# Centring and rectifying the rows of a feed-forward pass on ScalarE instead of VectorE, in a graph kernel for one Trainium2 core

## The chip, the cores and the metric

The kernel runs on one core of a Trainium2 chip. The core has a matrix engine (TensorE, PE in the tables; its weight loads are listed apart as PEld), three engines for element-wise work (VectorE or DVE, ScalarE or ACT, GpSimd or POOL), an engine that issues most transfers (SyncE or SP), and 16 DMA engines. Each compute engine takes its own instructions in program order and is held back only by semaphores. The metric is the time of one execution on the device in microseconds: 7522.6 us before the change, the median of three runs (7522.34 to 7525.95).

## The reference, cut to what matters

Two graph networks run one after the other over 100,000 rows of 128 features. The first has two attention layers over edges. The second ends in the part that this case is about: for every row a normalisation, a rectification, the addition of what the edges brought, a second normalisation and a feed-forward network.

```python
h = jnp.maximum(_layernorm(x, axis=-1), 0.0)      # input of the second network
...
y = x + z                                         # x is h above; z: sums over edges, gated
h2 = _layernorm(y, ln2_g, ln2_b)
ffn = jax.nn.gelu(h2 @ ffn_w1.T + ffn_b1, approximate=False) @ ffn_w2.T + ffn_b2
y2 = y + ffn
g = jnp.mean(y2, axis=0, keepdims=True)
s = jax.nn.sigmoid(jax.nn.relu(g @ se_w1.T + se_b1) @ se_w2.T + se_b2)
return y2 * s
```

The rectified normalisation is worked out in two steps: `max(x - mean, 0)` first, and the multiplication by the reciprocal root of the variance later, which may be done in this order because the root is positive.

## The kernel before, in words

The program has five parts, one behind the other: a preparing pass over all rows, two graph attention layers, the edge attention of the second network, the feed-forward pass (`ffn_pass`), and a last pass that scales all rows. Only `ffn_pass` is touched.

`ffn_pass` goes over 196 groups (`NG`) of 512 rows; a group lies as 128 partitions by `J = 4` rows of 128 features. Every engine has its own program, written as short functions with a lag each, and `run_steps` puts them in order: in step n a function with lag L works on group n - L, and within a step the functions stand in the order of the list. Steps 0 to 11 or so are written out, then a loop takes four steps per turn (45 turns on VectorE), and the rest is written out again. The lists are:

- SyncE: `load` (lag 0: rows X of `tab_x`, and Z of `tab_z`), `store` (6).
- VectorE: `scale` (2), `add_ffn` (5), `centre` (1), `take` (0).
- GpSimd: `rsqrt2` (1), `rsqrt1` (0), `add_rows` (6).
- TensorE: `down` (4), `turn` (2), `up` (3), `turn_back` (4).
- ScalarE: `down_bias` (4), `affine` (2), `gelu` (3).

A group passes through them like this. `take` (lines 1123 and 85 to 95) gets mean and variance of the rows of X. GpSimd's `rsqrt1` (line 1093) makes the reciprocal root. `centre` subtracts the mean and rectifies, in place in X, four instructions (line 1132); then it multiplies by the root and adds Z, giving Y (line 1136), and takes the statistics of Y (line 1139 and lines 85 to 95 again). `rsqrt2` (line 1097) makes the second root. In the next step `scale` (line 1149) normalises Y to HN; `turn` (line 1169) transposes HN into the accumulator pT; ScalarE's `affine` (line 1203) evicts it to hT with the layer's gain and offset. `up` (line 1176) multiplies by the first weight in four chunks pH, `gelu` (line 1209) evicts each, `down` (line 1182) multiplies by the second weight, `down_bias` (line 1214) evicts, `turn_back` (line 1189) transposes back, and `add_ffn` (line 1155) adds the result to Y. `add_rows` (line 1107) keeps a running sum for the last pass.

X, Z, Y, O and the statistics have four buffers (`SLOTS`), HN, hT, fT and GT have two, each accumulator one. `centre_steps` counts the instructions of `centre`, 3J + 7 per group; with it GpSimd's `rsqrt2`, VectorE's `take` and SyncE's `load` know that a group's `centre` is done. `take_steps` does the same for `take`.

Of the kernel before, what the change touches and what calls it, by code (L numbers as in the profile page):

```python
# [16 lines left out]
ACT = mybir.ActivationFunctionType  # L17
AX = mybir.AxisListType

P = 128  # L20
J = 4
# [3 lines left out]
SLOTS = 4  # L25
# [15 lines left out]
def run_steps(eng, count, stages, unroll=SLOTS):  # L41


    deepest = max(lag for lag, _ in stages)
    head = -(-deepest // unroll) * unroll + unroll
    turns = max(0, (count - 1 - head) // unroll)

    def straight(n):
        for lag, fn in stages:
            m = n - lag  # L50
            if 0 <= m < count:
                fn(Step(m, m // SLOTS, m // unroll, m, unroll, m == count - 1))

    if turns == 0:
        for n in range(count + deepest):
            straight(n)
        return
    for n in range(head):
        straight(n)
    with eng.Fori(0, turns) as i:  # L60
        for u in range(unroll):
            for lag, fn in stages:
                off = head + u - lag
                fn(Step(i * unroll + off, i * (unroll // SLOTS) + off // SLOTS, i + off // unroll, off, unroll, False))
    for n in range(head + turns * unroll, count + deepest):
        straight(n)
# [7 lines left out]
def need(eng, sem, value):  # L74

    if not (isinstance(value, int) and value <= 0):
        eng.wait_ge(sem, value)


def moments(v, c, bn, mean, vpe, tmp, sign=1.0, eps=None):  # L80

    m0, q0, m1, q1 = bn[:, :, 1], bn[:, :, 2], bn[:, :, 4], bn[:, :, 5]
    c.put(v.tensor_tensor(tmp[:, 0], m0, m1, ALU.add))
    c.put(v.tensor_tensor(tmp[:, 1], m0, m1, ALU.subtract))
    c.put(v.tensor_tensor(tmp[:, 2], q0, q1, ALU.add))
    c.sync()
    c.put(v.tensor_scalar(mean, tmp[:, 0], 0.5 * sign, None, ALU.mult))
    c.put(v.tensor_tensor(tmp[:, 1], tmp[:, 1], tmp[:, 1], ALU.mult))  # L90
    c.sync()
    c.put(v.scalar_tensor_tensor(tmp[:, 2], tmp[:, 1], P / 4.0, tmp[:, 2], ALU.mult, ALU.add))
    c.sync()
    if eps is None:
        c.put(v.tensor_scalar(vpe, tmp[:, 2], 1.0 / P, EPS, ALU.mult, ALU.add))  # L95
    else:
        c.put(v.scalar_tensor_tensor(vpe, tmp[:, 2], 1.0 / P, eps, ALU.mult, ALU.add))
# [541 lines left out]
def edge_attention(nc, k):  # L639
# [8 lines left out]
    K_TAKE = R + 7  # L648
    K_CENTRE = R + 8
    K_SCALE = 7  # L650
# [5 lines left out]
    with ExitStack() as ctx, ExitStack() as blocks:  # L656
# [191 lines left out]
        def _(act):  # L848
# [31 lines left out]
            def roots(st):  # L880

                act.wait_ge(centre_steps, (st.m + 1) * K_CENTRE)
                need(act, h_ready, st.m - 7)
# [42 lines left out]
        def _(v):  # L926
# [35 lines left out]
            def centre(st):  # L962
                s = st.slot
                v.wait_ge(u_ready, st.m + 1)
                need(v, centre_steps, st.m * K_CENTRE)
                c = cc.at(st.m * K_CENTRE)
                c.put(v.tensor_scalar(eps2[:, :], V[:, st.wslot, 0], EPS, None, ALU.mult))
# [3 lines left out]
                moments(v, c, bnu, mu[:, st.wslot], V[:, st.wslot, 1], tmpu, eps=eps2[:, :])  # L971
                assert c.n == K_CENTRE

# [64 lines left out]
def ffn_pass(nc, k):  # L1038

    N, NG = k.N, k.NG  # L1040
    K_TAKE = J + 7
    K_CENTRE = 3 * J + 7
    K_SCALE = J
    used = []
    with ExitStack() as ctx, ExitStack() as blocks:
        def sb(name, shape, dt=F32):
            return ctx.enter_context(nc.sbuf_tensor("f_" + name, list(shape), dt))

        def sem(name):
            used.append(ctx.enter_context(nc.semaphore(name + "_f")))  # L1050
            return used[-1]

        X = sb("X", [P, SLOTS, J, P])
        Z, Y, O = (sb(n, [P, SLOTS, J, P]) for n in ("Z", "Y", "O"))
        bn = sb("bn", [P, 2, J, 6])
        tmpm = sb("tmpm", [P, 3, J])
        mean, vpe, mu, vu, r1, r2 = (sb(n, [P, SLOTS, J]) for n in ("mean", "vpe", "mu", "vu", "r1", "r2"))
        HN = sb("HN", [P, 2, J, P])
        total, tail = sb("total", [P, J, P]), sb("tail", [P, J, P])
        hT, fT = sb("hT", [P, 2, GROUP]), sb("fT", [P, 2, GROUP])  # L1060
# [3 lines left out]
        rows_in = [sem(f"rows_in{s}") for s in range(SLOTS)]  # L1064
        y2_out = [sem(f"y2_out{s}") for s in range(SLOTS)]
        (r1_in, r2_in, take_steps, centre_steps, scale_steps, y2_ready, tr_done, hT_ready, up_done, gelu_ready, down_done,
         fT_ready, back_done, sum_done, gsum_in, total_init, total_summed, tail_in) = (
            sem(n) for n in ("r1_in", "r2_in", "take_steps", "centre_steps", "scale_steps", "y2_ready", "tr_done", "hT_ready",
                             "up_done", "gelu_ready", "down_done", "fT_ready", "back_done", "sum_done", "gsum_in", "total_init", "total_summed", "tail_in"))
        block = blocks.enter_context(nc.Block())  # L1070

        @block.sync
        def _(sp):
            def load(st):
                need(sp, centre_steps, (st.m - 3) * K_CENTRE)
                sp.dma_start(X[:, st.slot], k.rows_of(k.x1_t, st)).then_inc(rows_in[st.slot], 16)
                sp.dma_start(Z[:, st.slot], k.rows_of(k.z_t[0:N, :], st)).then_inc(rows_in[st.slot], 16)
# [35 lines left out]
        @block.vector  # L1113
        def _(v):
            ct, cc, cs = (Chain(v, x) for x in (take_steps, centre_steps, scale_steps))

            def take(st):
                s, p = st.slot, st.slot % 2
                v.wait_ge(rows_in[s], 32 * (st.k + 1))
                need(v, centre_steps, (st.m - 1) * K_CENTRE)  # L1120
                c = ct.at(st.m * K_TAKE)
                for j in range(J):
                    c.put(v.bn_stats(bn[:, p, j], X[:, s, j]))
                c.sync()
                moments(v, c, bn[:, p], mean[:, s], vpe[:, s], tmpm)

            def centre(st):
                s, p = st.slot, st.slot % 2
                v.wait_ge(r1_in, st.m + 1)
                c = cc.at(st.m * K_CENTRE)  # L1130
                for j in range(J):
                    c.put(v.tensor_scalar(X[:, s, j], X[:, s, j], mean[:, s, j:j + 1], 0.0, ALU.subtract, ALU.max))
                c.sync()
                need(v, y2_ready, st.m - 3)
                for j in range(J):
                    c.put(v.scalar_tensor_tensor(Y[:, s, j], X[:, s, j], r1[:, s, j:j + 1], Z[:, s, j], ALU.mult, ALU.add))
                c.sync()
                for j in range(J):
                    c.put(v.bn_stats(bn[:, p, j], Y[:, s, j]))
                c.sync()  # L1140
                moments(v, c, bn[:, p], mu[:, s], vu[:, s], tmpm)

            def scale(st):
                s, p = st.slot, st.slot % 2
                v.wait_ge(r2_in, st.m + 1)
                need(v, tr_done, st.m - 1)
                c = cs.at(st.m * K_SCALE)
                for j in range(J):
                    c.put(v.tensor_scalar(HN[:, p, j], Y[:, s, j], mu[:, s, j:j + 1], r2[:, s, j:j + 1], ALU.subtract, ALU.mult))

            def add_ffn(st):
                v.wait_ge(back_done, st.m + 1)
                need(v, y2_out[st.slot], 16 * st.k)
                need(v, sum_done, st.m - 3)
                v.tensor_tensor(O[:, st.slot], Y[:, st.slot], pN[:, :].rearrange("p (j f) -> p j f", j=J), ALU.add).then_inc(y2_ready, 1)

            run_steps(v, NG, [(2, scale), (5, add_ffn), (1, centre), (0, take)])
            v.wait_ge(total_summed, 1)
            v.tensor_scalar(k.gsum[:, :], pG[:, 0:1], 1.0 / N, None, ALU.mult).then_inc(gsum_in, 1)
            v.wait_ge(gsum_in, 1)  # L1160
# [37 lines left out]
        @block.scalar  # L1198
        def _(act):
            def affine(st):  # L1200
                act.wait_ge(tr_done, st.m + 1)
                need(act, up_done, (st.m - 1) * 4)
                act.activation(hT[:, st.slot % 2], pT[:, :], ACT.Identity, bias=k.col["ln2_b"][:, :], scale=k.col["ln2_g"][:, :]).then_inc(hT_ready, 1)

            def gelu(st):
                need(act, down_done, st.m - 1)
                for c in range(4):
                    act.wait_ge(up_done, st.m * 4 + c + 1)
                    act.activation(GT[:, st.slot % 2, c], pH[c][:, :], ACT.Gelu, bias=k.fb1[:, c:c + 1]).then_inc(gelu_ready, 1)  # L1209

            def down_bias(st):
                act.wait_ge(down_done, st.m + 1)
                need(act, back_done, st.m - 1)
                act.activation(fT[:, st.slot % 2], pF[:, :], ACT.Identity, bias=k.col["ffn_b2"][:, :]).then_inc(fT_ready, 1)  # L1214

            run_steps(act, NG, [(4, down_bias), (2, affine), (3, gelu)])

        blocks.close()
        clear_semaphores(nc, used)
# [596 lines left out]
```

## Time and profile before

| what | value |
|---|---|
| median of three runs | 7522.6 us |
| profiled execution | 7517.46 us |
| its span, first to last instruction | 7515.6 us |
| feed-forward pass, about | 5500 to 7125 us of the span |
| busy over the span: TensorE, VectorE, GpSimd, ScalarE | 79%, 73%, 59%, 40% |

The shares over the whole span mix five passes with different limits, so only rows of the pass itself tell something about it. Busy times are sums of recorded instructions; the ends of TensorE's instructions are modelled, and a weight load overlaps the products before it. In the rows an arrow `<-` stands between what is written and what is read, "x4" is the number of instructions merged into one row, and what stands in brackets at a row's end is the idle time of that engine just before the row, with what ended it.

### The profile page before, as it was taken

To read this page: it belongs to the slowest core of one execution; us is meant where nothing else is said; L and a number is where in the kernel's file an instruction comes from. 1 tells how busy PE (TensorE), PEld (TensorE's weight loads), DVE (VectorE), ACT (ScalarE), POOL (GpSimd) and SP (SyncE) were. 2 spreads that over 40 slices of the span, in tenths; PEclk is the share of its full clock that TensorE was granted. 3 is DMA by queue.
4 is the path that set the end of the run, shared out by engine and by line. 5 is a ranking of instruction groups with operands and counts; after the bars stand their busy time and mean duration, and the time that the engine had idled before them with its cause. 6 is when DMAs were issued, how large, how long until landed. Compare 5 with 4: busy or idle time off the path is not lost. (4 is left out here: it accounts for less than half of the span.)

```text
span 7515.6 us, 122032 instructions
## 1 busy us (share of the span) xinstructions
PE 5913.5 (79%) x25323; PEld 4217.4 (56%) x25323; DVE 5494.7 (73%) x22338; ACT 3011.6 (40%) x6787; POOL 4438.8 (59%) x3625
## 2 busy tenths in 40 slices
PE   6999777777777769899993777777869999999800
PEld 3555566666666657777773666666634444444400
DVE  7999344444444458878776888888879999999876
ACT  4666211111111122222223877777835555555400
POOL 2222688888888868888886776766644444444300
PEclk8999766666666667777776777676789999999955
DMA  7999444444444434434442222222222222222299
GB/s 254 363 367 364 142 121 121 121 120 119 121 121 121 120 99 120 118 116 117 118 116 71 70 70 67 70 68 68 63 87 96 96 96 96 96 96 96 98 403 392
DMA packets 908037, 1048.10 MB, mean 139 GB/s; under 512 B 354744, under 2 KB 523476, under 8 KB 907680
## 3 DMA queue, kind: packets, MB, share of 16 engines
q1 hardware_dynamic: 634896, 807.87, 32.4%
q0 software_dynamic: 244560, 185.50, 10.4%
q10 hardware_dynamic: 28224, 51.39, 1.8%
q14 instruction: 307, 2.51, 0.1%
q8 instruction: 50, 0.82, 0.0%
HBM read 467.04 MB, written 597.95 MB: 142 GB/s over the span
## 5 line engine op out<-in xcount | busy, mean ns | idle before, releaser
L578 DVE TENSOR_TENSOR g_MH<-g_MH 125x4 f32<-125x4 f32 x200 | 32.9, 164 | 935.1 <-PE g_pL L499 920.8
L1176 PE MATMUL f_pH<-f_hT,F1T 128*128 128x512 f32 x1568 | 707.9, 594 | 0.0
L1182 PE MATMUL f_pF<-f_GT,F2T 128*128 128x512 f32 x1568 | 705.4, 592 | 0.0
L1097 POOL TENSOR_TENSOR f_r<-f_vu,half 128x4 f32<-128x4 f32 x196 | 199.6, 1018 | 793.8 <-DVE f_vu L95 793.8
L795 POOL DMA_INDIRECT tab_z<-e_O,e_OB x400 | 482.3, 1206 | 313.6 <-DVE e_O L728 162.3
L233 POOL DMA_INDIRECT g_XS<-tab_h,g_IB x400 | 539.9, 1350 | 124.1 <-issue 102.1
L525 ACT ACTIVATE g_ST<-g_MH 125x16 f32<-125x16 f32 x200 | 46.5, 232 | 1406.7 <-DVE g_A L591 1406.7
L233 POOL DMA_INDIRECT e_XX<-tab_x,e_IB x400 | 513.1, 1283 | 140.0 <-issue 137.6
L233 POOL DMA_INDIRECT g_XS<-tab_xx,g_IB x400 | 514.9, 1287 | 124.3 <-issue 124.3
L233 POOL DMA_INDIRECT g_XD<-tab_xx,g_IB x400 | 515.7, 1289 | 121.9 <-issue 121.9
L1209 ACT ACTIVATE f_GT<-f_pH,fb 128x512 f32<-128x512 f32 x784 | 538.9, 687 | 101.9 <-PE f_pH L1176 99.8
L467 PE MATMUL g_pTs<-ident,g_XS 125*128 125x125 f32 x800 | 149.4, 318 | 544.0 <-DMA g_XD<-tab_xx,g_IB 437.3
L434 POOL DMA_INDIRECT tab_h<-g_O,g_OB x400 | 501.1, 1253 | 126.6 <-issue 100.4
L434 POOL DMA_INDIRECT tab_x<-g_O,g_OB x400 | 490.4, 1226 | 130.9 <-issue 129.4
L1680 POOL TENSOR_TENSOR rstd<-vpe,half 128x4 f32<-128x4 f32 x196 | 205.3, 1047 | 552.4 <-DVE vpe L95 552.4
L839 PE MATMUL e_pV<-WVT,e_hT 128*125 128x128 f32 x800 | 285.2, 456 | 267.0 <-DVE e_A L1014 267.0
L467 PEld LDWEIGHTS g_pTs<-ident,g_XS 125*128 125x128 f32 x800 | 101.8, 160 | 690.7 <-DMA g_XD<-tab_xx,g_IB 500.6
L1176 PEld LDWEIGHTS f_pH<-f_hT,F1T 128*128 128x128 f32 x1568 | 283.7, 191 | 283.3 <-issue 283.3
L1182 PEld LDWEIGHTS f_pF<-f_GT,F2T 128*128 128x128 f32 x1568 | 282.7, 190 | 281.6 <-issue 281.6
L499 PE MATMUL g_pL<-g_bent_att,g_lr 128*125 128x4 f32 x1600 | 387.3, 312 | 0.0
L1214 ACT ACTIVATE f_fT<-f_pF,c_ffn_b 128x512 f32<-128x512 f32 x196 | 134.7, 687 | 627.5 <-PE f_pF L1182 627.5
L498 PE MATMUL g_pL<-g_bent_att,g_lr 128*125 128x4 f32 x1600 | 382.0, 309 | 0.0
(419 smaller groups left out, 17994.6 us busy)
## 6 DMA issues: line engine op xcount, KB each, us to landing
tab_xx<-X SPq DMA_DIRECT2D x196, 512.0 KB, 4.8
tab_st<-g_ST SPq DMA_DIRECT2D x200, 265.6 KB
tab_z<-g_zero SPq DMA_DIRECT2D x100, 512.0 KB
X<-in_x SPq DMA_DIRECT2D x196, 256.0 KB, 4.6
tab_h<-H1N SPq DMA_DIRECT2D x196, 256.0 KB, 4.6
tab_x<-X SPq DMA_DIRECT2D x196, 256.0 KB, 4.8
f_X<-tab_x SPq DMA_DIRECT2D x196, 256.0 KB, 2.8
f_Z<-tab_z SPq DMA_DIRECT2D x196, 256.0 KB, 3.0
```

The costliest lines, as they stand in the source:

```text
L233: return pool.indirect_dma_start(to, None, table, bass.IndirectOffsetOnAxis(index, 0), bounds_check=last_row, oob_is_err=False)
L434: pool.indirect_dma_start(out_t, bass.IndirectOffsetOnAxis(OB[:, st.slot, t:t + 1], 0), O[:, st.slot, t], None, bounds_check=last_row, oob ...
L467: last = nc.tensor.transpose(to[:, t * EP:(t + 1) * EP], rows[:, s, t], k.ident[0:EP, 0:EP])
L498: nc.tensor.matmul(pL[p][0:EP, at:at + H], lr[:, p, 0, edges], bent_att[:, :], start=False, stop=False)
L499: last = nc.tensor.matmul(pL[p][0:EP, at + H:at + 2 * H], lr[:, p, 1, edges], bent_att[:, :], start=False, stop=True)
L795: pool.indirect_dma_start(k.z_t[0:N, :], bass.IndirectOffsetOnAxis(OB[:, st.slot, t:t + 1], 0), O[:, st.slot, t], None, bounds_check=last_ ...
L839: nc.tensor.matmul(pV[p][0:EP, t * P:(t + 1) * P], hT[:, st.slot, 0, t * EP:(t + 1) * EP], W["WVT"][:, :], start=True, stop=False)
L1097: pool.tensor_tensor(r2[:, st.slot], vu[:, st.slot], k.half[:, 0:J], ALU.pow).then_inc(r2_in, 1)
L1176: nc.tensor.matmul(pH[c][:, :], k.F1T[:, c], hT[:, st.slot % 2], start=True, stop=True).then_inc(up_done, 1)
L1182: last = nc.tensor.matmul(pF[:, :], k.F2T[:, c], GT[:, st.slot % 2, c], start=c == 0, stop=c == 3)
L1209: act.activation(GT[:, st.slot % 2, c], pH[c][:, :], ACT.Gelu, bias=k.fb1[:, c:c + 1]).then_inc(gelu_ready, 1)
L1680: pool.tensor_tensor(rstd[:, st.slot], vpe[:, st.slot], half[:, 0:J], ALU.pow).then_inc(rstd_ready, 1)
```

## The change

The four instructions of line 1132 leave VectorE. ScalarE gets a function `centre_rows` with lag 1, which stands in its list behind `affine` and ahead of `gelu`. It waits until `take` of its group is done and then runs four activations in place in X: rectification with the negative mean as the bias of each row. For that, `take` now stores the mean with its sign turned (`nmean`). The last of the four raises a new semaphore, `centred`, on which VectorE's `centre` waits ahead of the multiplication by the root. `centre` keeps its wait for `rsqrt1`, and counts J instructions fewer.

```diff
-    K_CENTRE = 3 * J + 7
+    K_CENTRE = 2 * J + 7
...
-                moments(v, c, bn[:, p], mean[:, s], vpe[:, s], tmpm)
+                moments(v, c, bn[:, p], nmean[:, s], vpe[:, s], tmpm, sign=-1.0)
...
             def centre(st):
                 s, p = st.slot, st.slot % 2
                 v.wait_ge(r1_in, st.m + 1)
                 c = cc.at(st.m * K_CENTRE)
-                for j in range(J):
-                    c.put(v.tensor_scalar(X[:, s, j], X[:, s, j], mean[:, s, j:j + 1], 0.0, ALU.subtract, ALU.max))
-                c.sync()
+                v.wait_ge(centred, st.m + 1)
                 need(v, y2_ready, st.m - 3)
...
-            run_steps(act, NG, [(4, down_bias), (2, affine), (3, gelu)])
+            def centre_rows(st):
+                act.wait_ge(take_steps, (st.m + 1) * K_TAKE)
+                for j in range(J):
+                    last = act.activation(X[:, st.slot, j], X[:, st.slot, j], ACT.Relu, bias=nmean[:, st.slot, j:j + 1])
+                last.then_inc(centred, 1)
+
+            run_steps(act, NG, [(4, down_bias), (2, affine), (1, centre_rows), (3, gelu)])
```

On ScalarE, in the second step of a loop turn, the rows of one step stood like this before (pF, pT and pH are the accumulators of the down-projection, of the transposes and of the up-projection; REGISTER_ALU and ISA rows work out loop counts and waits):

```order
L1214 ACTIVATE f_fT<-f_pF,c_ffn_b 128x512
L1201 REGISTER_ALU
L77 REGISTER_ALU
L1203 ACTIVATE f_hT<-f_pT,c_ln_b,c_ln_g 128x512
L1208 REGISTER_ALU
L1209 ACTIVATE f_GT<-f_pH,fb 128x512
```

and stand like this now (line numbers of the changed kernel):

```order
L1212 ACTIVATE f_fT<-f_pF,c_ffn_b 128x512
L77 REGISTER_ALU
L1201 ACTIVATE f_hT<-f_pT,c_ln_b,c_ln_g 128x512
L1215 ISA
L1217 ACTIVATE f_X<-f_X,f_nmean 128x128 x4
L1206 REGISTER_ALU
L1207 ACTIVATE f_GT<-f_pH,fb 128x512
```

The four activations on X, with a wait of their own (the ISA row), have come between the eviction of the transposes and the first GELU.

On VectorE, at the start of a loop turn, from the branch on, the order was this before (HN: the normalised rows for the transposes; O: the sum with the feed-forward result; r: the reciprocal roots):

```order
L60 UNCONDITIONAL_BRANCH
L60 ISA
L77 REGISTER_ALU
L1149 TENSOR_SCALAR f_HN<-f_Y,f_mu,f_r 128x128 x4
L1152 REGISTER_ALU
L77 ISA
L77 REGISTER_ALU
L1155 TENSOR_TENSOR f_O<-f_Y,f_pN 128x512
L1129 REGISTER_ALU
L1132 TENSOR_SCALAR f_X<-f_X,f_mean 128x128 x4
L130 ISA
L1136 SCALAR_TENSOR_TENSOR f_Y<-f_X,f_r,f_Z 128x128 x4
```

and is this now:

```order
L1147 TENSOR_SCALAR f_HN<-f_Y,f_mu,f_r 128x128 x4
L1150 REGISTER_ALU
L77 ISA
L77 REGISTER_ALU
L1153 TENSOR_TENSOR f_O<-f_Y,f_pN 128x512
L1129 REGISTER_ALU
L1134 SCALAR_TENSOR_TENSOR f_Y<-f_X,f_r,f_Z 128x128 x4
```

The pass over X is gone from between the sum O and the multiplication that gives Y; the scale pass still stands ahead of both, and everything else has kept its place.

## Rows read from the trace of the kernel before

**Rows 1.** Busy us by engine in a stretch of the pass, with clock.

```profile
core 0: us, PE busy (x) PEld busy (x) DVE busy (x) ACT busy (x) POOL busy (x), PEclk, DMA share, GB/s
6200.00:6400.00 200.00, 191.32 (x590) 92.81 (x589) 189.29 (x858) 99.09 (x147) 82.64 (x75) 1.00 0.28 94
```

**Rows 2.** VectorE in order of time: start us, length us, engine, line, operation.

```profile
6406.04 2.06 DVE L1149 TENSOR_SCALAR f_HN<-f_Y,f_mu,f_r 128x128 f32<-128x128 f32 x4 [0.37 <-issue]
...
6409.52 1.14 DVE L1136 SCALAR_TENSOR_TENSOR f_Y<-f_X,f_r,f_Z 128x128 f32<-128x128 f32 x4
6414.41 1.11 DVE L1149 TENSOR_SCALAR f_HN<-f_Y,f_mu,f_r 128x128 f32<-128x128 f32 x4
...
6417.57 1.14 DVE L1136 SCALAR_TENSOR_TENSOR f_Y<-f_X,f_r,f_Z 128x128 f32<-128x128 f32 x4
6422.34 1.12 DVE L1149 TENSOR_SCALAR f_HN<-f_Y,f_mu,f_r 128x128 f32<-128x128 f32 x4
...
6430.28 1.11 DVE L1149 TENSOR_SCALAR f_HN<-f_Y,f_mu,f_r 128x128 f32<-128x128 f32 x4
...
6438.68 2.06 DVE L1149 TENSOR_SCALAR f_HN<-f_Y,f_mu,f_r 128x128 f32<-128x128 f32 x4 [0.38 <-issue]
```

**Rows 3.** All engines in order of time, a turn's first step and the next.

```profile
6307.80 1.01 POOL L1093 TENSOR_TENSOR f_r<-f_vpe,half 128x4 f32<-128x4 f32 x1 [0.78 <-DVE f_vpe L95]
6308.09 2.06 DVE L1149 TENSOR_SCALAR f_HN<-f_Y,f_mu,f_r 128x128 f32<-128x128 f32 x4 [0.37 <-issue]
...
6308.98 0.69 ACT L1214 ACTIVATE f_fT<-f_pF,c_ffn_b 128x512 f32<-128x512 f32 x1 [3.26 <-PE f_pF L1182]
...
6310.29 0.65 PE L1169 MATMUL f_pT<-ident,f_HN 128*128 128x128 f32 x4 [1.43 <-DVE f_HN L1149]
...
6310.78 3.60 PE L1176 MATMUL f_pH<-f_hT,F1T 128*128 128x512 f32 x8
6311.06 0.78 ACT L1203 ACTIVATE f_hT<-f_pT,c_ln_b,c_ln_g 128x512 f32<-128x512 f32 x1 [1.40 <-PE f_pT L1169]
...
6311.84 0.69 ACT L1209 ACTIVATE f_GT<-f_pH,fb 128x512 f32<-128x512 f32 x1
...
6314.72 1.02 POOL L1097 TENSOR_TENSOR f_r<-f_vu,half 128x4 f32<-128x4 f32 x1 [4.65 <-DVE f_vu L95]
...
6316.47 1.11 DVE L1149 TENSOR_SCALAR f_HN<-f_Y,f_mu,f_r 128x128 f32<-128x128 f32 x4
...
6317.65 1.27 POOL L1107 TENSOR_TENSOR f_total<-f_total,f_O 128x512 f32<-128x512 f32 x1
...
6318.10 1.50 DVE L1132 TENSOR_SCALAR f_X<-f_X,f_mean 128x128 f32<-128x128 f32 x4
...
6318.52 3.60 PE L1176 MATMUL f_pH<-f_hT,F1T 128*128 128x512 f32 x8
```

**Rows 4.** Waits, 5560 to 7060 us: us in total, times, longest.

```profile
PE f_pT L1169 <- DVE f_HN L1149: 62.1, 43, 1.5
...
DVE f_HN L1149 <- issue: 16.9, 45, 0.4
```

**Rows 5.** Edge pass: ScalarE's rows by line (busy us, mean ns), and in time.

```profile
L892 ACT ACTIVATE e_XX<-e_XX,e_nmean 125x128 f32<-125x128 f32 x800 | 243.0, 386 | 18.0 <-DVE e_V L95 18.0
...
5004.66 2.43 ACT L892 ACTIVATE e_XX<-e_XX,e_nmean 125x128 f32<-125x128 f32 x8
```

**Rows 6.** Second graph layer in order of time: VectorE waits for ScalarE.

```profile
2943.29 1.27 ACT L220 ACTIVATE g_DR<-g_DR,g_FB 125x128 f32<-125x128 f32 x4
...
2944.70 1.51 DVE L228 SCALAR_TENSOR_TENSOR g_XD<-g_XD,g_FB,g_DR 125x128 f32<-125x128 f32 x4 [3.32 <-ACT g_DR L220]
```

**Rows 7.** TensorE at a low clock, and an idle stretch with its clock.

```profile
5522.58 6.19 PE L1176 MATMUL f_pH<-f_hT,F1T 128*128 128x512 f32 x8
...
3014.34 0.62 PE L467 MATMUL g_pTs<-ident,g_XS 125*128 125x125 f32 x4 [3.30 <-DMA g_XS<-tab_h,g_IB]
...
3013.00:3014.00 1.00, 0.00 (x0) 0.00 (x0) 0.86 (x5) 0.00 (x0) 0.82 (x1) 1.00 0.30 68
```

More of the change, by code:

```diff
@@ L1056, in ffn_pass @@
         tmpm = sb("tmpm", [P, 3, J])
-        mean, vpe, mu, vu, r1, r2 = (sb(n, [P, SLOTS, J]) for n in ("mean", "vpe", "mu", "vu", "r1", "r2"))
+        nmean, vpe, mu, vu, r1, r2 = (sb(n, [P, SLOTS, J]) for n in ("nmean", "vpe", "mu", "vu", "r1", "r2"))
         HN = sb("HN", [P, 2, J, P])
@@ L1066, in ffn_pass @@
         (r1_in, r2_in, take_steps, centre_steps, scale_steps, y2_ready, tr_done, hT_ready, up_done, gelu_ready, down_done,
-         fT_ready, back_done, sum_done, gsum_in, total_init, total_summed, tail_in) = (
+         fT_ready, back_done, sum_done, gsum_in, total_init, total_summed, tail_in, centred) = (
             sem(n) for n in ("r1_in", "r2_in", "take_steps", "centre_steps", "scale_steps", "y2_ready", "tr_done", "hT_ready",
-                             "up_done", "gelu_ready", "down_done", "fT_ready", "back_done", "sum_done", "gsum_in", "total_init", "total_summed", "tail_in"))
+                             "up_done", "gelu_ready", "down_done", "fT_ready", "back_done", "sum_done", "gsum_in", "total_init", "total_summed", "tail_in", "centred"))
         block = blocks.enter_context(nc.Block())
```

## The prediction

> **What bounds the kernel now.** The change touches one of the five passes, the feed-forward pass, so I read the busy times and the granted clock of that stretch first, then a few of its steps in order of time, then the waits. The pass handles 196 groups of 512 rows. Over 200 us of its steady part VectorE is busy 189.29 and TensorE 191.32, at a granted clock of 1.00, that is 2.4 GHz; ScalarE is busy 99.09 [rows 1]. Two engines look full, and only the order of time tells which one sets the pace. VectorE's scale pass (line 1149) starts at 6406.04, 6414.41, 6422.34, 6430.28 and 6438.68 [rows 2]: four steps in 32.64 us, 8.16 each, an ordinary step 7.93 (6414.41 to 6422.34). TensorE's up-projections start 7.74 apart when nothing holds them (6310.78 and 6318.52) [rows 3], and once in four steps TensorE waits for the scale pass: 62.1 us in 43 waits over the 1500 us looked at [rows 4]. So VectorE is the bound, by 0.2 us in an ordinary step, and TensorE is close behind.
>
> The fourth step is longer for a visible reason. The scale pass there has 0.37 or 0.38 us of "issue" ahead of it (45 such waits, one per turn of the four-step loop) [rows 2, 4]; meanwhile GpSimd's reciprocal root of line 1093 starts (6307.80 against 6308.09), and the four scale instructions take 2.06 us rather than 1.11 [rows 2, 3].
>
> **What the change removes.** Four VectorE instructions per group, line 1132. In an ordinary step they take 1.50 us, since GpSimd's addition of line 1107 has started ahead of them (6317.65 against 6318.10) [rows 3]. With the 0.04 up to the next instruction VectorE loses 1.54 and keeps 7.93 - 1.54 = 6.39 us of work. The instructions of TensorE, GpSimd and the DMA queues stay as they are, and the sign of the mean costs nothing: it is a constant of an instruction that is there already.
>
> **What it adds on ScalarE.** Four activations of 128 by 128 per group. The edge pass runs the same function with the same kind of bias in place on 125 by 128 rows: 386 ns for one, and eight in 2.43 us, so (2.43 - 0.386) / 7 = 0.292 apart [rows 5]. Four take 3 x 0.292 + 0.386 = 1.26 us. As work that is hidden, for ScalarE is half idle. No table load is added either: in the order of the changed kernel the pass still has one, ahead of its first GELU.
>
> **What it moves, and the ring that this closes.** ScalarE takes its work in order, and the new rows of group n-1 stand behind the affine eviction of group n-2. That eviction needs the transposes of group n-2, these need the scale pass of group n-2, and VectorE runs that scale pass in the same step, just ahead of the place where it now waits for the rows. Queued behind that wait on VectorE are the rest of centre (n-1), take (n) and, in the next step, scale (n-1), for which TensorE's next transposes wait. So one turn of this ring is one step, and more buffers would not shorten it. Its length, from one scale start to the next:
> - The scale pass: 1.11 (the row of 6414.41) [rows 2].
> - To the transposes: 0.14 (6308.09 + 2.06 = 6310.15 to 6310.29), in a step in which TensorE stood waiting, as it will [rows 3].
> - The transposes: 0.65, and 0.12 to the eviction (6310.94 to 6311.06) [rows 3].
> - The eviction until the next activation starts: 0.78 (6311.06 to 6311.84) [rows 3].
> - The new activations: 1.26.
> - ScalarE to VectorE: 0.14, from the nearest such pair, masked rows in the second graph layer: 2943.29 + 1.27 = 2944.56 to 2944.70, where VectorE had waited 3.32 [rows 6].
> - The rest of centre, take, and the way to the next scale: 4.77 (6417.57 to 6422.34) [rows 2]. GpSimd's second root lies inside it: 6314.72 + 1.02 = 6315.74, before the scale of 6316.47 needs it [rows 3].
>
> Together 1.11 + 0.14 + 0.65 + 0.12 + 0.78 + 1.26 + 0.14 + 4.77 = **8.97 us** for an ordinary step. VectorE's addition of line 1155 costs nothing: it falls into VectorE's new wait, and would cost its 0.68 if that wait were gone. TensorE's own 7.74 fit into 8.97. ScalarE is free when the transposes end: line 1214 runs from 6308.98 to 6309.67, ahead of the transposes of 6310.29 [rows 3]. The GELUs come 1.26 later than now: the eviction starts 0.12 after the transposes, and 0.12 + 0.78 + 1.26 + 4 x 0.69 = 4.9 us after them the last GELU is done. The down-projection starts about half of 7.74, 3.9, after them and reads that last chunk some 2.6 later (three quarters of the 3.60 that the other projection takes), so TensorE does not wait for it.
>
> Once per loop turn I add what is seen now [rows 2]: 0.95 for the clash with GpSimd (2.06 - 1.11), 0.47 for the branch (6430.28 to 6438.68 is 8.40, less 7.93) and 0.12 in the step behind it (6409.52 to 6414.41 is 4.89, against 4.77). That is 1.54. The branch stays in the ring, and GpSimd's root still follows the same VectorE instruction.
>
> On who gets through first, the Trainium skill (SBUF — State Buffer, Who interferes with whom) says that VectorE and GpSimd hold a shared port pair as a lock, and that issue order decides who blocks. By that rule the clash stays as long as the branch delays the scale pass, and the sum is the one below; if the order flipped, it would be rival 3. The trace agrees so far: 2.06 with GpSimd first, 1.11 with the scale first.
>
> **The sum.** The ring binds from about the third group to the last: 194 steps with 45 turns. After: 194 x 8.97 + 45 x 1.54 = 1740 + 69 = 1809 us. Before: 180 looped steps of 8.16 and 14 others of 7.93, 1469 + 111 = 1580. The difference is **+229 us**. The profiled execution took 7517.5 us (its span 7515.6), which gives 7747; the median of the runs lies 5.1 above it, so I add that, rounded up: **7752 us**.
>
> **The unknown costs, from both sides.** The three ways between engines (0.14, 0.12, 0.14) could be half as long or half as long again, 0.2 either way, and VectorE's part up to the 4.89 of the step behind a turn; an ordinary step then takes 8.77 to 9.29. The turn: 0 if clash and branch fall away, 2.0 if branches on the other engines add a third. Ends: 194 x 8.77 = 1701, +121; 194 x 9.29 + 45 x 2.0 = 1892, +312. None goes below nothing, for the shortest ring is longer than today's 8.16. The middle values come from rows in which the waiting engine stood idle, so I keep them.
>
> **The rivals.**
> 1. *Faster*: the rows are ready when VectorE comes to them, VectorE falls to 6.39, and TensorE's 7.74 is the bound: 194 x 7.74 = 1502, less 1580, is -78: **7445 us**. For it: VectorE is the bound today and ScalarE is half idle. It decides once the new activations can start ahead of the eviction of their step. Against: the order has them behind it, so ScalarE would have to be through 2.6 us earlier than the ring lets it. The Trainium skill (Perfetto Trace Analysis, Optimizing Scalar/DVE Operations) says that "if DVE is saturated, offloading some work to Scalar (or even GPSIMD) may make sense". By that rule the time would be these 7445 us; the trace agrees with it as far as busy time goes. 5 in 100.
> 2. *No change*: the wait is half covered, and the ring comes out at 8.16, **7523 us**. It would take 0.8 off a sum of which the scale, the transposes, the eviction, the activations and VectorE's part, all seen in rows, make 8.57. 3 in 100.
> 3. *The turn costs nothing any more*: 194 x 8.97 = 1740, +160: **7683 us**. For: VectorE now pauses in each step, in which its fetching could get ahead. Against: the pause is not where the branch is. 12 in 100.
> 4. *The clock falls.* TensorE will stand 8.97 - 7.74 = 1.23 us idle in a step, 2.8 in that of a turn. If this took it to 1.2 GHz, an up-projection would take 6.19 rather than 3.60, as in the pass's first step [rows 7]; of the 2.59 lost the next step's 1.23 would take a part, and 1.36 x 45 = 61 would stay: **7814 us**. Against: in the second graph layer it stood idle 3.30 ahead of 3014.34, with the clock at 1.00 in the microsecond before [rows 7], and today's 1.43 idle leave it at 1.00 [rows 1, 3]. With other lengthenings of the ring 12 in 100; beyond the range on that side, 2.
>
> That the change does not do what it says is ruled out by the order: the four instructions are gone from VectorE and stand on ScalarE.
>
> **How the numbers follow.** The forecast has 66 in 100. The range, 7675 to 7840, takes in rivals 3 and 4 and most of the bounds; it leaves out rivals 1 and 2 and the outer ends. About 0.2% (15 us) is what a measurement of this kernel can tell from no change: faster 0.05, same 0.03, slower 0.92.
>
> **What would show it.** VectorE waits for the new activations in nearly every one of 194 steps, 2.6 us each (8.97 - 6.39), about 500 us in all; TensorE waits for the scale pass in nearly every step, not in one of four, for 1.2 us; the new group on ScalarE is busy about 240 us; scale passes start 8.97 apart, 9.36 over four steps; one in four takes 2.06; the clock stays at 1.00. I am wrong if VectorE's wait is short or TensorE's are gone (rivals 1 and 2), if no scale pass takes 2.06 (rival 3), or if projections of 6 us appear behind the turns (rival 4).

## The result, and the profile after

The changed kernel takes 7745.65 us (median of four runs, 7743.21 to 7756.81) against 7524.27 before: a ratio of 1.0297, 95% interval 1.0279 to 1.0315, or 221 us more. The forecast was 7752.

In the two profiled executions the pass itself, from its first to its last row statistics, went from 1585.0 us (5504.8 to 7089.8) to 1800.4 (5515.0 to 7315.4), 215 us more. It also began 10 us later, behind passes that the change does not touch, which is why the spans differ by 226.

The busy times of the same stretch as in [rows 1], with the columns given there, and waits between 5560 and 7060 us as in [rows 4], both of the changed kernel:

```profile
6200.00:6400.00 200.00, 177.88 (x512) 83.93 (x511) 139.71 (x670) 106.96 (x214) 70.12 (x64) 0.95 0.25 85
```

```profile
DVE f_Y L1134 <- ACT f_X L1217: 388.7, 162, 2.9
...
PE f_pT L1167 <- DVE f_HN L1147: 168.1, 134, 2.3
...
DVE f_HN L1147 <- issue: 15.6, 39, 0.4
```

VectorE has gone from 189 us busy to 140, and is not the shorter for it: it waits for ScalarE's new rows in every one of the 162 steps of that stretch, 2.4 us each. TensorE, which waited for the scale pass in 43 steps, now does so in 134. In the other 28 of the 162, each behind one of 28 up-projections of more than 3.75 us, it comes late to its transposes itself. The granted clock, 1.00 before, is 0.95.

By line, over the whole pass (busy us, mean ns, idle time ahead with its cause), the moved work and the instruction that waits for it:

```profile
L1134 DVE SCALAR_TENSOR_TENSOR f_Y<-f_X,f_r,f_Z 128x128 f32<-128x128 f32 x784 | 223.4, 347 | 471.3 <-ACT f_X L1217 471.3
...
L1217 ACT ACTIVATE f_X<-f_X,f_nmean 128x128 f32<-128x128 f32 x784 | 248.3, 391 | 14.6 <-DVE f_vpe L95 14.6
```

The work itself costs what was expected (248 us of ScalarE, 240 forecast). The 471 us of waiting that it causes on VectorE are more than the 260 us of VectorE's work that went away.

Then an ordinary step of the changed kernel in order of time, followed by the step of a loop turn (all engines; the rows that [rows 2, 3] had of before):

```profile
6410.60 1.12 DVE L1147 TENSOR_SCALAR f_HN<-f_Y,f_mu,f_r 128x128 f32<-128x128 f32 x4
...
6411.77 0.66 PE L1167 MATMUL f_pT<-ident,f_HN 128*128 128x128 f32 x4 [0.86 <-DVE f_HN L1147]
...
6412.55 0.78 ACT L1201 ACTIVATE f_hT<-f_pT,c_ln_b,c_ln_g 128x512 f32<-128x512 f32 x1 [0.91 <-PE f_pT L1167]
6413.23 1.27 ACT L1217 ACTIVATE f_X<-f_X,f_nmean 128x128 f32<-128x128 f32 x4
...
6414.59 1.14 DVE L1134 SCALAR_TENSOR_TENSOR f_Y<-f_X,f_r,f_Z 128x128 f32<-128x128 f32 x4 [2.28 <-ACT f_X L1217]
...
6419.37 1.11 DVE L1147 TENSOR_SCALAR f_HN<-f_Y,f_mu,f_r 128x128 f32<-128x128 f32 x4
...
6428.62 2.06 DVE L1147 TENSOR_SCALAR f_HN<-f_Y,f_mu,f_r 128x128 f32<-128x128 f32 x4 [0.40 <-issue]
...
6430.81 0.65 PE L1167 MATMUL f_pT<-ident,f_HN 128*128 128x128 f32 x4 [2.31 <-DVE f_HN L1147]
6431.30 5.30 PE L1174 MATMUL f_pH<-f_hT,F1T 128*128 128x512 f32 x8
...
6438.52 1.11 DVE L1147 TENSOR_SCALAR f_HN<-f_Y,f_mu,f_r 128x128 f32<-128x128 f32 x4
...
6440.31 0.60 PE L1167 MATMUL f_pT<-ident,f_HN 128*128 128x128 f32 x4
```

The ring can be read off hand by hand: scale 1.12, way 0.05, transposes 0.66, way 0.12, eviction 0.68 until the next activation starts, activations 1.27, way 0.09, the rest of VectorE's step 4.78 (6414.59 to 6419.37). That is 8.77 us, and 6410.60 to 6419.37 is 8.77. Nothing in the step is outside it.

The turn's step shows what the forecast did not expect. The up-projection behind it takes 5.30 us, not 3.60. The clock there, microsecond by microsecond (columns as in [rows 1]; the clock is the third value from the end):

```profile
6430.00:6431.00 1.00, 0.19 (x2) 0.19 (x3) 1.00 (x2) 0.00 (x0) 0.60 (x1) 1.00 0.00 0
6431.00:6432.00 1.00, 1.00 (x6) 0.69 (x6) 0.28 (x1) 0.41 (x1) 0.00 (x0) 1.00 0.00 0
6432.00:6433.00 1.00, 1.00 (x3) 0.32 (x2) 0.00 (x0) 1.00 (x4) 0.00 (x0) 0.59 0.66 254
6433.00:6434.00 1.00, 1.00 (x3) 0.48 (x2) 0.37 (x2) 1.00 (x3) 0.00 (x0) 0.50 0.77 168
...
6435.00:6436.00 1.00, 1.00 (x2) 0.25 (x2) 0.97 (x7) 0.22 (x1) 0.00 (x0) 0.70 0.05 16
6436.00:6437.00 1.00, 1.00 (x7) 0.70 (x6) 0.89 (x7) 0.83 (x2) 0.23 (x1) 1.00 0.00 0
```

TensorE stood idle for 2.31 us, worked again from 6430.81, and in this turn was put to 1.2 GHz (0.50) a good microsecond later, when it was already busy. From 6436 the clock is back at 1.00.

### The profile page after: what moved, and what is told of

It reads as the page before. It is cut to its first block and busy times, and to the rows that moved or that the text cites. A ratio compares the mean times of both kernels' runs of the same rounds, so it can differ in the third digit from the quotient of the medians.

```text
span 7741.5 us, 121903 instructions
## 1 busy us (share of the span) xinstructions
PE 5990.9 (77%) x25323; PEld 4242.6 (55%) x25323; DVE 5252.6 (68%) x21554; ACT 3187.0 (41%) x7571; POOL 4442.8 (57%) x3625
## 5 line engine op out<-in xcount | busy, mean ns | idle before, releaser
L1174 PE MATMUL f_pH<-f_hT,F1T 128*128 128x512 f32 x1568 | 759.7, 630 | 0.0
L1134 DVE SCALAR_TENSOR_TENSOR f_Y<-f_X,f_r,f_Z 128x128 f32<-128x128 f32 x784 | 223.4, 347 | 471.3 <-ACT f_X L1217 471.3
L1207 ACT ACTIVATE f_GT<-f_pH,fb 128x512 f32<-128x512 f32 x784 | 482.5, 682 | 35.7 <-PE f_pH L1174 35.0
L1174 PEld LDWEIGHTS f_pH<-f_hT,F1T 128*128 128x128 f32 x1568 | 303.1, 204 | 316.8 <-issue 316.8
```

The source lines that it names most:

```text
L1174: nc.tensor.matmul(pH[c][:, :], k.F1T[:, c], hT[:, st.slot % 2], start=True, stop=True).then_inc(up_done, 1)
```

## Experiments

All ratios are against the kernel before, in runs on the same chip. Differences from the changed kernel are taken from its 7745.65 us; the kernel before took 7524.27, 7525.46 and 7526.82 us in the three sets of runs.

**Rows first.** The place of the new function in ScalarE's order is the one thing changed:

```diff
-            run_steps(act, NG, [(4, down_bias), (2, affine), (1, centre_rows), (3, gelu)])
+            run_steps(act, NG, [(1, centre_rows), (4, down_bias), (2, affine), (3, gelu)])
```

> The changed kernel with one thing moved: ScalarE's new rows stand first in its list, ahead of the down-projection's eviction and of the affine eviction, so that they need nothing of their own step. Theory (the ring: the loss is a wait, made by the place of the rows in ScalarE's order): VectorE's wait for the rows shrinks to well under 1 us a step, TensorE's 7.74 becomes the bound, 194 x 7.74 = 1502 against 1580 before: about 7446 us, 1% below the kernel before. Rival (the loss is the work: four small activations are slow on ScalarE, or get in the way of the GELUs): the order changes nothing, about 7746 us, 3% above.

Measured: 7446.24 us, ratio 0.9894 (0.9879 to 0.9909), 1.06% faster than the kernel before and 299 us faster than the changed one, with the same instructions. The stretch of busy times, a wait between 5560 and 7060, and a step in order of time, all of this kernel:

```profile
6200.00:6400.00 200.00, 200.00 (x619) 98.57 (x618) 168.78 (x798) 134.59 (x260) 86.13 (x78) 1.00 0.30 100
```

```profile
DVE f_Y L1134 <- ACT f_X L1217: 103.2, 145, 0.8
```

```profile
6413.02 1.26 ACT L1217 ACTIVATE f_X<-f_X,f_nmean 128x128 f32<-128x128 f32 x4
6414.38 1.14 DVE L1134 SCALAR_TENSOR_TENSOR f_Y<-f_X,f_r,f_Z 128x128 f32<-128x128 f32 x4 [0.74 <-ACT f_X L1217]
...
6416.10 0.60 PE L1167 MATMUL f_pT<-ident,f_HN 128*128 128x128 f32 x4
...
6416.89 0.77 ACT L1201 ACTIVATE f_hT<-f_pT,c_ln_b,c_ln_g 128x512 f32<-128x512 f32 x1
```

The rows are done 1.8 us ahead of the step's transposes (6414.28 against 6416.10); in the changed kernel they were done 2.7 us behind the transposes' start (6414.50 against 6411.77). TensorE is busy for 200.00 of 200 us. The 0.74 us that VectorE still waits cost nothing, for TensorE is the bound. So the loss is not the work on ScalarE.

**Wait only.** The kernel before, with the rows on VectorE as they were and one wait added in `centre`:

```diff
                 c = cc.at(st.m * K_CENTRE)
+                need(v, hT_ready, st.m)
                 for j in range(J):
                     c.put(v.tensor_scalar(X[:, s, j], X[:, s, j], mean[:, s, j:j + 1], 0.0, ALU.subtract, ALU.max))
```

> The kernel before, with the rows left on VectorE, and one wait added: centre waits for the affine eviction of the step ahead of its pass over the rows. Nothing is moved to ScalarE. Theory (the ring): the ring closes without any work moved. In the changed kernel an ordinary step took 8.77, of which 2.04 lie between the start of the eviction and VectorE's multiplication; here that is 0.77 + 0.14 + 0.90 = 1.81, so 8.54 a step, 194 x 8.54 + 45 x 1.6 = 1729 against 1580: about 7673 us, 2% above the kernel before. Rival (the work on ScalarE): nothing was moved, so 7524 us, as before.

Measured: 7693.85 us, ratio 1.0224 (1.0208 to 1.0239). One step in order of time, and the wait between 5560 and 7060 (L1150 is the scale pass here, L1133 the rows, L1204 the eviction):

```profile
6425.06 1.11 DVE L1150 TENSOR_SCALAR f_HN<-f_Y,f_mu,f_r 128x128 f32<-128x128 f32 x4
...
6427.00 0.78 ACT L1204 ACTIVATE f_hT<-f_pT,c_ln_b,c_ln_g 128x512 f32<-128x512 f32 x1 [0.60 <-PE f_pT L1170]
...
6427.89 0.87 DVE L1133 TENSOR_SCALAR f_X<-f_X,f_mean 128x128 f32<-128x128 f32 x4 [1.12 <-ACT f_hT L1204]
6428.80 1.14 DVE L1137 SCALAR_TENSOR_TENSOR f_Y<-f_X,f_r,f_Z 128x128 f32<-128x128 f32 x4
```

```profile
DVE f_X L1133 <- ACT f_hT L1204: 206.9, 166, 2.0
```

Scale passes of this kernel, two at the starts of turns (2.06) and two of ordinary steps:

```profile
6434.05 2.06 DVE L1150 TENSOR_SCALAR f_HN<-f_Y,f_mu,f_r 128x128 f32<-128x128 f32 x4 [0.39 <-issue]
...
6453.05 1.11 DVE L1150 TENSOR_SCALAR f_HN<-f_Y,f_mu,f_r 128x128 f32<-128x128 f32 x4
6461.56 1.12 DVE L1150 TENSOR_SCALAR f_HN<-f_Y,f_mu,f_r 128x128 f32<-128x128 f32 x4
6470.55 2.06 DVE L1150 TENSOR_SCALAR f_HN<-f_Y,f_mu,f_r 128x128 f32<-128x128 f32 x4 [0.39 <-issue]
```

From the eviction's start to the multiplication it is 1.80 (1.81 expected), and scale passes of ordinary steps lie 8.51 apart (8.54 expected). Three quarters of the loss come back without any work on ScalarE. The 20 us above the expectation lie in the turns: from 6434.05 to 6470.55 is 36.50, which is 2.46 more than four times 8.51, where 1.6 had been put in; 22 of the 166 up-projections between 5560 and 7060 take more than 3.75 us. The low clock had been left out of that sum.

**Filler.** The changed kernel with an idle product ahead of the transposes:

```diff
                 p = st.slot % 2
+                nc.tensor.matmul(pG[:, :], k.F2T[:, 0], k.F1T[:, :, :].rearrange("p c f -> p (c f)"), start=True, stop=True)
                 pe.wait_ge(scale_steps, (st.m + 1) * K_SCALE)
```

> The changed kernel, with one idle product of 128 by 512 on TensorE ahead of the transposes of each step (constant operands, an accumulator that is unused until the end). It takes 0.86 us, and TensorE has 8.77 - 7.74 = 1.03 to spare, so the ring stays as it is. Theory (behind most loop turns the up-projection runs at 1.2 GHz because TensorE stood idle for 2.3 us, and this costs 0.6 per such turn): with the idle time of a turn down to 1.5 the clock stays up, no up-projection takes over 3.6 us, about 33 x 0.6 = 20 us less than the changed kernel, 7726 us. Rival (the longer step behind a turn is the ring's own, the clock only goes with it): 7746 us or a little more.

Measured: 7722.98 us, ratio 1.0259 (1.0245 to 1.0273), 23 us less than the changed kernel. A turn's step on TensorE, and the stretch of busy times:

```profile
6413.12 1.02 PE L1164 MATMUL f_pG<-F1T,F2T 128*128 128x512 f32 x2
6415.60 0.65 PE L1168 MATMUL f_pT<-ident,f_HN 128*128 128x128 f32 x4 [1.45 <-DVE f_HN L1147]
6416.09 3.60 PE L1175 MATMUL f_pH<-f_hT,F1T 128*128 128x512 f32 x8
```

```profile
6200.00:6400.00 200.00, 192.42 (x568) 89.98 (x567) 140.73 (x680) 107.40 (x219) 72.85 (x66) 1.00 0.26 85
```

The turn's idle time is down from 2.31 to 1.45 us, the clock stays at 1.00, and none of the 164 up-projections between 5560 and 7060 takes more than 3.60 us (28 of 162 take more than 3.75 in the changed kernel). More work on TensorE has made the kernel faster, so the low clock is a cause and not a companion, worth about 20 us.

**Eight steps per turn.** VectorE's loop in the changed kernel, twice as long:

```diff
-            run_steps(v, NG, [(2, scale), (5, add_ffn), (1, centre), (0, take)])
+            run_steps(v, NG, [(2, scale), (5, add_ffn), (1, centre), (0, take)], 2 * SLOTS)
```

> The changed kernel with VectorE's loop written over eight steps per turn, not four: 22 turns, not 45. Theory (each turn costs the ring 1.62 us: the branch, the clash of the scale pass with GpSimd's root, the step behind it; and 0.6 more where the clock falls): 23 x 1.62 + 17 x 0.6 = 47 us less than the changed kernel, about 7698 us. Rival (the long step comes every four groups for another reason, such as the four buffers): still one long step in four, 7746 us.

Measured: 7756.31 us, ratio 1.0303 (1.0287 to 1.0319). Neither theory gave this time. VectorE around a turn (L95 ends `take`), and the wait between 5560 and 7060:

```profile
6466.13 0.17 DVE L95 TENSOR_SCALAR f_vpe<-f_tmpm 128x4 f32<-128x4 f32 x1
6469.64 1.11 DVE L1147 TENSOR_SCALAR f_HN<-f_Y,f_mu,f_r 128x128 f32<-128x128 f32 x4 [3.33 <-issue]
```

```profile
DVE f_HN L1147 <- issue: 61.8, 18, 3.6
```

The long step now comes every eight groups, so it does belong to the branch and not to the four buffers. But the idle time ahead of the scale pass is 3.33 to 3.61 us instead of 0.40, which takes back what the fewer turns gave. (By then GpSimd is through, and the scale takes 1.11.) What makes that time grow is not shown here. The Trainium skill (Advanced Engine Details and Errata, ISA Cache) describes an instruction cache of two lines of 256 instructions; whether this is the reason no run shows. A step has 31 VectorE instructions without its waits, so eight steps are 248 and more.

**No loop.** The changed kernel with `64 * SLOTS` in the same place, so that all steps are written out:

> The changed kernel with all of VectorE's steps of the pass written out one behind the other, without a loop. The loop of eight steps had kept one long step per turn, but its idle time ahead of the scale pass had grown from 0.40 to 3.33 us. Theory (the branch makes the long step and, through the idle time of TensorE, the low clock): no long step and no low clock, 194 x 8.77 = 1701, +121 on the kernel before: about 7645 us. Rival (fetching instructions is slow as such, the branch only gathers it): straight code is no better, 7700 us or more.

Measured: 7653.96 us, ratio 1.0168 (1.0151 to 1.0185). Two scale passes, one behind the other:

```profile
6462.00 1.11 DVE L1147 TENSOR_SCALAR f_HN<-f_Y,f_mu,f_r 128x128 f32<-128x128 f32 x4
...
6470.77 1.11 DVE L1147 TENSOR_SCALAR f_HN<-f_Y,f_mu,f_r 128x128 f32<-128x128 f32 x4
```

They are 8.77 apart, and no step between 6400 and 6515 takes more than 8.89; one of the 170 up-projections between 5560 and 7060 is long. The turns with all that hangs on them cost 92 us; the ring's ordinary steps are what is left of the loss.

**Four more activations, in the ring and off it.** A second function with four activations of a constant, at two places; of the two last lines the first stands in the kernel with the work in the ring, the second in the one with it off the ring:

```diff
+            def extra(st):
+                need(act, extra_done, st.m)
+                for j in range(J):
+                    last = act.activation(D4[:, j], k.F2T[:, j], ACT.Relu, bias=k.fb1[:, 0:1])
+                last.then_inc(extra_done, 1)
...
-            run_steps(act, NG, [(4, down_bias), (2, affine), (1, centre_rows), (3, gelu)])
+            run_steps(act, NG, [(4, down_bias), (2, affine), (1, extra), (1, centre_rows), (3, gelu)])
+            run_steps(act, NG, [(4, down_bias), (2, affine), (1, centre_rows), (3, gelu), (1, extra)])
```

> The changed kernel with four more activations of 128 by 128 on ScalarE per group (of a constant, into a tile that nobody reads), placed between the affive eviction and the new rows, that is in the ring. Theory (the ring): each step grows by their 4 x 0.292 = 1.17 us, 194 x 1.17 = 227 us, less what the post-turn slack now hides of the low clock (up to 20): 7953 to 7973 us. Rival (ScalarE has room, it is busy for 5.4 us of 8.8 a step): the extra work is hidden, 7746 us.

> The changed kernel with the same four extra activations, placed behind the GELUs of a step, that is off the ring. Theory (the ring): ScalarE is through with its GELUs 4.9 us after the transposes, with these 6.1, ahead of the down-projection's end at 7.3; nothing of the ring waits for them: 7746 us, as the changed kernel. Rival (ScalarE's load is what costs): as much as in the ring, some 7960 us.

Measured: in the ring 7962.23 us, ratio 1.0578 (1.056 to 1.0595), 217 us over the changed kernel; off it 7742.68, ratio 1.0285 (1.0268 to 1.0302), the time of the changed kernel. VectorE's wait between 5560 and 7060, in the ring:

```profile
DVE f_Y L1135 <- ACT f_X L1224: 507.5, 145, 4.0
```

and off it:

```profile
DVE f_Y L1135 <- ACT f_X L1224: 389.2, 162, 2.9
```

The same work costs 217 us at one place of ScalarE's order and nothing at another, two functions further on. In the ring each wait is 3.5 us rather than 2.4, longer by about the 1.17 that was put in.

**The kernel before without a loop.** `64 * SLOTS` in its VectorE list:

> The kernel before with all of VectorE's steps of the pass written out, without a loop. Theory (VectorE sets the pace of the kernel before, at 7.93 a step, and a turn adds 32.64 - 4 x 7.93 = 0.92): 45 x 0.92 = 41 us less, about 7483 us; TensorE's 7.74 stays below. Rival (TensorE sets the pace and the turn is covered): 7524 us.

Measured: 7487.59 us, ratio 0.9947 (0.9931 to 0.9964), 39 us less (41 expected). Two scale passes, one behind the other:

```profile
6408.71 1.11 DVE L1149 TENSOR_SCALAR f_HN<-f_Y,f_mu,f_r 128x128 f32<-128x128 f32 x4
6416.64 1.11 DVE L1149 TENSOR_SCALAR f_HN<-f_Y,f_mu,f_r 128x128 f32<-128x128 f32 x4
```

VectorE did set the pace of the kernel before, at 7.93 a step.

## Why the prediction was right, and where it was not

**VectorE bounds the kernel before: right.** Taking away only VectorE's branches saves 39 us, where the steps of 7.93 and 8.16 gave 41.

**The ring closes and its steps are the time: right, and shown.** Only the wait (no work moved) gives most of the loss, the work without the wait gives a gain, work added in the ring costs its full length, and the same work off the ring costs nothing.

**The ring's length: 8.97 forecast, 8.77 measured.** Three terms were too long. The way from the scale to the transposes is 0.05, not 0.14; the eviction holds ScalarE for 0.68 until the next activation, not 0.78; the way to VectorE is 0.09, not 0.14. The other terms were each 0.01 short. Two of the three were read in the first step of a turn [rows 3] and belong to that place. Behind a scale pass of 2.06 the way to the transposes is 0.13 in the changed kernel too (6428.62 + 2.06 = 6430.68 to 6430.81). And the 0.78 lies between an eviction and a GELU that waits for TensorE: in the kernel before, the first GELU starts 1.06 us after its up-projection in 182 of 196 groups (6310.78 to 6311.84), while it is 0.71 behind the eviction in 138 and 0.78 in 43. The new activations do not wait for TensorE themselves, and the first starts before the eviction's row has ended. Over 194 steps that is 39 us too much.

**The turn: 1.54 forecast.** Where the clock stays up, a turn of four steps takes 36.70 us, so 36.70 - 4 x 8.77 = 1.62. The clash with GpSimd (2.06) and the branch stayed as forecast; the 0.08 more is the way of 0.13, which the turn's step keeps while the others have 0.05.

**The clock: wrong.** The forecast held that it stays at 1.00, and set rival 4 at 12 in 100 on the strength of 3.30 us of idle time in the second graph layer, with the clock at 1.00 in the microsecond before TensorE began again at 3014.34 [rows 7]. That row stands too early. In the turn of the changed kernel shown above, too, the clock is at 1.00 until TensorE is back at work, and falls then. Behind the 3.30 us it did the same, in the trace of the kernel before (columns as in [rows 1]):

```profile
3014.00:3015.00 1.00, 0.66 (x6) 0.69 (x7) 0.97 (x5) 0.36 (x3) 0.69 (x2) 1.00 0.07 22
3015.00:3016.00 1.00, 1.00 (x11) 1.00 (x9) 0.97 (x4) 1.00 (x3) 0.98 (x1) 0.79 0.27 47
3016.00:3017.00 1.00, 1.00 (x6) 1.00 (x7) 0.97 (x3) 1.00 (x3) 0.72 (x1) 0.50 0.56 53
```

So the clock fell behind the very gap that was held against rival 4, and these rows spoke for the rival. Of the 43 turns whose two ends are in the trace, 32 take 37.2 to 37.3 us and 11 take 36.7, where the clock stayed up. So rival 4's mechanism was there, but its price was 0.6 for such a turn, not 1.36. The projection takes 1.7 longer instead of 2.59, since the clock is back before it ends, and the next step's spare time, 8.77 - 7.74 = 1.03, takes its part of that: the transposes of 6440.31 start 0.63 later than 0.05 after their scale pass (6438.52 + 1.11 + 0.05 = 6439.68). With 32 in 43, 45 x 32/43 x 0.6 = 20 us, and the filler gave back 23.

**The sum came out by errors that partly cancel, so that 7752 lies within 7 us of the result is in part luck.** 229 - 39 for the shorter ring + 4 for the turn + 20 for the clock = 214. The pass grew by 215 in the trace, and the medians differ by 221.

**Rival 1: its price was right, 7445, for another kernel.** That was the time if the rows were ready when VectorE comes to them, decided by whether they can start ahead of the eviction. Putting them there gave 7446. The advice quoted there from the Trainium skill (Perfetto Trace Analysis, Optimizing Scalar/DVE Operations), to offload a saturated VectorE onto ScalarE, agrees with 7446 and not with 7746: in this kernel it holds under that condition, with TensorE at 7.74 a step next in line.

## What to carry to other kernels

When work moves to an idle engine, ask behind which instruction of that engine it will stand and what that instruction waits for. If this is something that the receiver of the work has itself just produced in the same step, a ring has closed. Its length, added up hand, is the new step wherever it is longer than the work of every engine, whatever the busy shares say. What cured it here was the place in the order: work whose inputs are a step old goes ahead of everything that depends on the present step.

## What the runs showed of the hardware

- TensorE lost its high clock at gaps of 2.31 us in 32 of 43 turns and kept it in 11, with gaps of the same length; it lost it behind 3.30 us in the second graph layer, and at none of the gaps of some 1.45 us, 43 each in the kernel before and in the filler's. The length of the gap alone does not tell. What else does was not tried.
- An unneeded product per step, 1.02 us in its row, put into such a gap, made the kernel 23 us faster.
- The idle time at VectorE's loop branch was 0.40 us with four steps in the body and 3.33 to 3.61 with eight; written out without a branch, the steps ran at the ring's 8.77.
